# A feature-crossing recommendation tower in fp32: xk read from PSUM, single tiles split in rings, GpSimd making half of the low parts

### What does this kernel compute?

```python
e = stack([tbl_f[ids[:, f]] for f in range(39)], axis=1)        # (512, 39, 16)
x0 = xk = e
for idx, (W, b) in enumerate(params):                            # W: (39, 39 or 64, 128)
    z = relu(einsum('bhd,bkd,hks->bsd', x0, xk, W) + b[None, :, None])
    if idx != 2:
        xk = z[:, :64, :]; direct.append(z[:, 64:, :])
    else:
        direct.append(z)
z = sum(concatenate(direct, axis=1), axis=-1)
h = concatenate([z, dense_ctx], axis=1)
h = relu(h @ W_top1 + b_top1); h = relu(h @ W_top2 + b_top2); y = h @ W_top3
```

### Which lines change?

- xk is no longer copied to SBUF. ScalarE first writes direct01, then applies bias and relu from z back into z in PSUM: first the maps into the other half of the partitions, then in place, six activations one after the other. VectorE's products of layers 1 and 2 read their second operand from z of the layer before; the first group of the next layer 0 waits on TensorE for the last product of layer 1.
- Split tiles: 8 single tiles in each of layers 1 and 2 instead of 3 pairs (6 tiles); each is one tile of its pair, the other stays whole. High parts have a ring of 2, low parts a ring of 3.
- Low parts: GpSimd makes those of 4 tiles in each layer, VectorE those of the other 4 and of the stacked tile, two groups after the product; TensorE's pass over a low part follows two groups after the tile's high passes.
- GpSimd's gathers are interleaved with its low parts, about one gather for each group of the loop.
- The idle transposes of TensorE ahead of the first real transposes: 27 instead of 56. Some banks and semaphores are renamed to suit.

```diff
-SPLIT = {0: (), 1: ((4, 5), (10, 11), (14, 15)), 2: ((4, 5), (10, 11), (14, 15))}
+
+SPLIT = {0: {},
+         1: {1: "pool", 3: "dve", 5: "pool", 7: "dve", 9: "pool", 11: "dve", 13: "pool", 15: "dve"},
+         2: {1: "pool", 3: "dve", 5: "pool", 7: "dve", 18: "pool", 9: "dve", 11: "pool", 13: "dve"}}
 P_RING, B_RING = 8, 4
+H_RING, L_RING = 2, 3
...
-IDLE_TURNS = 56
+IDLE_TURNS = 27
+GATHERS_FIRST = 18
...
+            def lows_of(run, n):
+
+                g = run.groups[n]
+                for k, t in enumerate(g.tiles):
+                    if pool_low(g.layer, t):
+                        user = run.nth_back(cut, n, k, L_RING)
+                        if user:
+                            pool.wait_ge(s_low_pass, run.count(cut, *user))
+                        pool.wait_ge(s_high, run.count(split, n, k))
+                        pool.tensor_tensor(low[:, g.low_slot[k], :], prod[:, g.slot + k, :],
+                                           high[:, g.high_slot[k], :].bitcast(F32), ALU.subtract
+                                           ).then_inc(s_low_pool, 1)
+
+            gather(0, [f for f in range(F) if f not in small])
+            pool.wait_ge(s_turned, D // 4)
+            gather(1, range(GATHERS_FIRST))
+            first, rest = len(apart(layer(0, 0))), F - GATHERS_FIRST
+            over = len(prologue) - first
+            for n in range(len(prologue)):
+                lows_of(Run(prologue), n)
+                if n >= first:
+                    gather(1, range(GATHERS_FIRST + rest * (n - first) // over,
+                                    GATHERS_FIRST + rest * (n + 1 - first) // over))
+            first = max(TURN_AT) + 1
+            over = len(body) - first
+            for bt in range(BT - 1):
+                for n in range(len(body)):
+                    lows_of(Run(body, bt), n)
+                    if n >= first and bt + 2 < BT:
+                        if n == first:
+                            pool.wait_ge(s_turned, (bt + 2) * (D // 4))
+                        gather(bt + 2, range(F * (n - first) // over, F * (n + 1 - first) // over))
+            for n in range(len(tail)):
+                lows_of(Run(tail, BT - 1), n)
 
 
...
                         act.wait_ge(s_tile, tiles)
                     if l == 2:
                         relu(z[2], slice(0, P), c).then_inc(s_read[2], 1)
-                    else:
-                        relu(xk[l + 1][maps, :], maps, c)
-                        mm = relu(xk[l + 1][rest, :], maps, c)
+                        continue
+                    if c == 0 and (not isinstance(b, int) or b):
+                        act.wait_ge(s_sum01, b)
+                    relu(direct01[rest if l == 0 else maps, :], rest, c).then_inc(s_read[l], 1)
                 if l == 2:
                     return
+
+                for c in range(CH):
+                    act.wait_ge(s_read[l], b * CH + c + 1)
+                    relu(z[l][rest, :], maps, c).then_inc(s_doubled[l], 1)
+                for c in range(CH):
+                    act.wait_ge(s_doubled[l], b * CH + c + 1)
+                    mm = relu(z[l][maps, :], maps, c)
                 mm.then_inc(s_xk[l + 1], 1)
-                if not isinstance(b, int) or b:
-                    act.wait_ge(s_sum01, b)
-                for c in range(CH):
-                    mm = relu(direct01[rest if l == 0 else maps, :], rest, c)
-                mm.then_inc(s_read[l], 1)
 
...
-                    if is_cut(g):
-                        act.wait_ge(s_prod, run.products(n))
-                        user = run.back(n, lambda u, k: is_cut(u) and k == len(u.tiles) - 1)
-                        if user:
-                            act.wait_ge(s_tile, run.tiles(*user))
-                        if is_split(g):
-                            rows = ROWS[l][g.tiles[0]]
-                            act.activation(high[0:rows], prod[0:rows, g.slot:g.slot + 2, :], ACT.Copy
+                    for k, t in enumerate(g.tiles):
+                        if split(l, t):
+                            act.wait_ge(s_prod, run.products(n))
+                            user = run.nth_back(split, n, k, H_RING)
+                            if user:
+                                u = run.same(user[0])
+                                act.wait_ge(s_high_pass, run.count(split, *user))
+                                if pool_low(u.layer, u.tiles[user[1]]):
+                                    act.wait_ge(s_low_pool, run.count(pool_low, *user))
+                                else:
+                                    act.wait_ge(s_low_dve, run.count(dve_low, *user))
+                            act.activation(high[:, g.high_slot[k], :], prod[:, g.slot + k, :], ACT.Copy
                                            ).then_inc(s_high, 1)
-                        else:
-                            act.activation(stack[0:MAPS, :], prod[0:MAPS, g.slot + 1, :], ACT.Copy
-                                           ).then_inc(s_high, 1)
+                        elif stacked(l, t):
+                            act.wait_ge(s_prod, run.products(n))
+                            user = run.nth_back(cut, n, k, L_RING)
+                            if user:
+                                act.wait_ge(s_low_pass, run.count(cut, *user))
+                            act.activation(low[0:MAPS, g.low_slot[k], :], prod[0:MAPS, g.slot + k, :], ACT.Copy
+                                           ).then_inc(s_stack, 1)
 
...
             def low_part(run, n):
 
                 g = run.same(n)
-                rows = ROWS[g.layer][g.tiles[0]]
-                dve.wait_ge(s_high, run.cuts(n))
-                if is_split(g):
-
-                    dve.tensor_tensor(low[0:rows], prod[0:rows, g.slot:g.slot + 2, :],
-                                      high[0:rows].bitcast(F32), ALU.subtract).then_inc(s_low, 1)
-                else:
-                    dve.tensor_tensor(stack[MAPS:P, :], prod[0:MAPS, g.slot + 1, :],
-                                      stack[0:MAPS, :].bitcast(F32), ALU.subtract).then_inc(s_low, 1)
+                for k, t in enumerate(g.tiles):
+                    if not dve_low(g.layer, t):
+                        continue
+                    dst = low[:, g.low_slot[k], :]
+                    if split(g.layer, t):
+                        user = run.nth_back(cut, n, k, L_RING)
+                        if user:
+                            dve.wait_ge(s_low_pass, run.count(cut, *user))
+                        dve.wait_ge(s_high, run.count(split, n, k))
+                        dve.tensor_tensor(dst, prod[:, g.slot + k, :], high[:, g.high_slot[k], :].bitcast(F32),
+                                          ALU.subtract).then_inc(s_low_dve, 1)
+                    else:
+                        dve.wait_ge(s_stack, run.count(stacked, n, k))
+                        dve.tensor_tensor(dst[MAPS:P, :], prod[0:MAPS, g.slot + k, :], dst[0:MAPS, :].bitcast(F32),
+                                          ALU.subtract).then_inc(s_low_dve, 1)
 
             def groups(run):
+                lows_made = 0
                 for n, g in enumerate(run.groups):
+                    if g.layer and g.tiles[0] == 0:
+
+                        for m in range(lows_made, n):
+                            low_part(run, m)
+                        lows_made = n
                     l, b, size = g.layer, run.block(n), len(g.tiles)
                     rows = ROWS[l][g.tiles[0]]
                     dst = prod[0:rows, g.slot:g.slot + size, :]
...
                         in0 = x0rep[:, g.tiles[0]:g.tiles[0] + size, :]
-                        in1 = xk[l][:]
+                        in1 = z[l - 1]
                     in1 = in1.unsqueeze(1).broadcast_to((rows, size, COLS))
                     dve.tensor_tensor(dst, in0, in1, ALU.mult).then_inc(s_prod, 1)
                     if run.prologue and n == 2:
                         low_weights()
-                    if (n or not run.prologue) and is_cut(run.same(n - 1)):
-                        low_part(run, n - 1)
+                    for m in range(lows_made, n - LOW_LAG + 1):
+                        low_part(run, m)
+                        lows_made = m + 1
                     if not run.prologue and l == 2 and g.tiles == GROUPS[l][0]:
                         sum01(b)
...
@@ -1014,34 +1118,46 @@
                 g = run.groups[n]
                 l = g.layer
                 for k, t in enumerate(g.tiles):
-                    r, w, what = ROWS[l][t], w_at[l, t], kind(l, t)
-                    start = t == GROUPS[l][0][0]
-                    if what == "whole":
-                        mm = contract(l, raw(l, t, r), prod[0:r, g.slot + k, :], start, False)
-                    elif what == "stack":
-                        pe.wait_ge(s_high, run.cuts(n))
-                        contract(l, w_stack_low[:, w, :], stack[0:r, :], False, False)
-                        pe.wait_ge(s_low, run.cuts(n))
```

(164 more changed lines are left out.)

23 lines of the change are left out of this document (11 added, 12 removed).

### What did one profiled run look like?

One profiled execution on the slowest core, in us unless ns is written; L12 is line 12 of the kernel. 1 busy time (PEld: TensorE's weight loads), 2 busy tenths in 40 slices (PEclk: granted clock), 3 DMA queues, 4 the chain that ended last, 5 costly groups with the idle time before them and its releaser, 6 DMA issues.

```text
span 704.8 us, 6635 instructions
## 1 busy us (share of the span) xinstructions
PE 675.2 (96%) x2012; PEld 363.2 (52%) x2012; DVE 596.2 (85%) x351; ACT 205.9 (29%) x230; POOL 218.5 (31%) x143
## 2 busy tenths in 40 slices
PE   6788989999999999999999999999999999899997
PEld 5743444555455545555455545555555545354455
DVE  7667759998899889989999989988999997987581
ACT  1133133322242224222432225313322243123221
POOL 6378860068888100088688000000000000000000
PEclk9898999999999999999999999999999999999999
DMA  7699967996599539974799449962998269900000
GB/s 206 174 229 231 237 207 168 233 220 173 138 230 234 177 98 236 234 216 133 156 232 234 148 132 234 236 195 82 226 233 257 76 161 234 237 17 1 0 0 2
DMA packets 50501, 120.99 MB, mean 172 GB/s; under 512 B 11346, under 2 KB 22956, under 8 KB 50373
## 3 DMA queue, kind: packets, MB, share of 16 engines
q1 hardware_dynamic: 42951, 115.88, 66.0%
q10 hardware_dynamic: 3212, 3.77, 1.7%
q0 software_dynamic: 4320, 1.11, 1.6%
HBM read 118.17 MB, written 4.91 MB: 175 GB/s over the span
## 4 chain that ended last, share of the span: by engine, by line
PE 81%; DMA 11%; SPq 3%; DVE 3%; issue 1%; ACT 0%; DVEq 0%; ACTq 0%
PE banks L999 75%; DMA x0b<-x_dram 6%; DMA x0rep<-in_tbl_dram 2%; DMA x_dram<-turned 2%; DVE prod L896 2%; DMA x0rep<-x_dram 2%; PE banks L1086 1%; PE banks L951 1%; SPq L462 1%; PE banks L1080 1%; SPq L409 1%; PE banks L1079 1%; PE banks L956 1%; DVE low L852 1%; SPq L455 0%
## 5 line engine op out<-in xcount | busy, mean ns | idle before, releaser
L999 PE MATMUL banks<-prod,w_whole 128*128 128x512 f32 (+1 forms) x1056 | 472.3, 599 | 6.5 <-DVE prod L896 6.5
L896 DVE TENSOR_TENSOR prod<-x0rep,xk 128x2048 f32<-128x2048 f32 (+1 forms) x161 | 360.1, 2274 | 30.8 <-ACT xk L659 14.6
L999 PEld LDWEIGHTS banks<-prod,w_whole 128*128 128x128 f32 (+1 forms) x1056 | 201.4, 192 | 235.1 <-issue 225.7
L557 POOL DMA_INDIRECT emb<-in_tbl_dram,ids_sb x135 | 217.6, 1612 | 168.1 <-PE banks L956 114.0
L695 ACT ACTIVATE high<-prod 128x2048 fp32r<-128x2048 f32 x48 | 91.7, 1910 | 220.0 <-DVE prod L896 134.3
L852 DVE TENSOR_TENSOR low<-prod,high 128x2048 fp32r<-128x2048 f32 x48 | 109.9, 2289 | 29.1 <-ACT high L695 29.0
L999 PE MATMUL banks<-high,w_high 128*128 128x512 f32 x192 | 76.9, 481 | 0.0
L659 ACT ACTIVATE xk<-banks,bias 64x512 f32<-64x512 f32 x64 | 43.7, 683 | 91.5 <-PE banks L999 91.0
L896 DVE TENSOR_TENSOR prod<-x0b,x0a 117x2048 f32<-117x2048 f32 (+1 forms) x28 | 56.6, 2022 | 9.5 <-DMA x0b<-x_dram 9.5
L999 PE MATMUL banks<-high,w_low 128*128 128x512 f32 x192 | 59.6, 392 | 0.0
L999 PE MATMUL banks<-low,w_high 128*128 128x512 f32 x192 | 52.2, 394 | 7.2 <-DVE low L852 7.2
(11 more groups left out here) (78 smaller groups left out, 185.8 us busy)
## 6 DMA issues: line engine op xcount, KB each, us to landing
x0rep<-x_dram SPq DMA_DIRECT2D x312, 256.0 KB, 9.6
x0b<-x_dram SPq DMA_DIRECT2D x49, 468.0 KB
x0a<-x_dram SPq DMA_DIRECT2D x7, 468.0 KB
emb<-in_tbl_dram,ids_sb POOLq DMA_INDIRECT x135
x_dram<-turned SPq DMA_DIRECT2D x12, 156.0 KB
w_whole<-in_L_rec_w_dram SPq DMA_DIRECT2D x4, 256.0 KB, 3.3
x0rep<-in_L_rec_w_dram SPq DMA_DIRECT2D x6, 128.0 KB, 3.4
w_cols<-in_L_rec_w_dram ACTq DMA_DIRECT2D x1, 760.5 KB
```

Source lines behind the costliest of these rows:

```text
L557: pool.indirect_dma_start(emb[:, f, :], None, tables[f], bass.IndirectOffsetOnAxis(ap=column(f), axis=0)).then_inc(s_gather, 16)
L896: dve.tensor_tensor(dst, in0, in1, ALU.mult).then_inc(s_prod, 1)
L999: mm = pe.matmul(z[l][:, cols], weights, data[:, cols], start=start, stop=stop)
```

### What were the times without the change?

| | us |
|---|---|
| median of 3 (lowest to highest) | 704.98 (703.99 to 706.94) |
| the profiled execution: its own time | 706.57 |
| its span in the trace | 704.8 |
| PE busy | 675.2 (96%) |
| DVE busy | 596.2 (85%) |
| ACT busy | 205.9 (29%) |
| POOL busy | 218.5 (31%) |
| 248 to 322 us: PE / DVE / ACT / POOL busy | 74.0 / 67.5 / 23.0 / 18.4 |
| 0 to 105 us: PE / DVE / ACT / POOL busy | 85.7 / 70.6 / 25.6 / 72.3 |

### Did it help?

The edit cost 1.8% of the run time.

The changed kernel took 717.83 us (median of 4, 715.07 to 722.45), the kernel before 705.2 us on the same chips: a ratio of 1.0184, 95% interval 1.0152 to 1.0216. The profiled execution took 715.07 us, its span is 713.3 us.

What follows compares the result with a forecast made beforehand. TensorE was taken to set the loop's pace, so its work per block and new waits count. Terms -11 - 3.5 + 5 + 2 - 2 = -9.5 gave about 695.5 us, range 684 to 711.

Steps and rivals of the forecast that it cites:

- the forecast's list of what is added: Later xk: about +2 us on the path, so +5 over seven layer 1 to 2 transitions and +2 in the first block.
- The saving per split tile: In the loop, 1.72 us whole against 1.36 split; four more split tiles a block save 1.4 us, about -11 over 8 blocks.
- the idle transposes: At the start, 29 of 56 go, worth 4 us, of which 3.5 counted since gathers may land a little later.
- The longer way to xk: First block, layer 1 to layer 2: three more activations before the first product, +2 us, as nothing fills the gap.
- shorter waits for low parts: In the first block, TensorE's waits for low parts shrink and give about 2 us back.
- GpSimd as the strongest way to the other side: Low parts above about 5 us, or behind gathers, cost TensorE 2.5 us more a block: about 715 us; no separate chance.

### Why was the prediction wrong?

The prediction was 695.5 us, a gain of 9.5; the kernel went from 705.2 to 717.8 us, a loss of 12.6.

- **The main cause of the loss is ScalarE's order.** The change splits one tile in most groups, so TensorE needs a high part from ScalarE in most groups of layers 1 and 2. ScalarE works in program order, and the evacuation of the next block's layer 0, 3.75 us long, stands in the middle of layer 2 ahead of the high part of tile 18: that tile's product was done at 198.7 us, its high part began at 201.59, when the evacuation had ended. TensorE waits 2.1 us (1.5 in some blocks) for it, in six blocks. In five of them it then waits about 0.6 us at tile 9, whose high part stands behind the stacked tile's copy, and that copy waits for a place in the ring of low parts. With that evacuation moved four groups later and each evacuation done bank by bank, the kernel took 704.76 us, ratio 1.0000 to the kernel before (0.9970 to 1.0030): all of the loss came back, and in the profiled executions 12.3 of the 13.2 us came back in the stretch from layer 1's stacked tile to layer 2's, over six blocks. The move alone took the 2.1 us wait away and gave 4.7 us; bank by bank alone left the wait as it was and gave 2.0 us, which is not clear of noise. The wait at tile 9 stayed at 0.4 to 0.9 us with the evacuation moved, which points to the ring; a ring of more places was not tried.
- **The step that failed** is the forecast's list of what is added. It followed xk to the first product of layer 2 and priced that at 0.7 us of wait in each of seven transitions, +5 us; TensorE waited there 0.2 us by the trace (about 0.35 from start to start), in four of them. It had no term for the high parts behind the other evacuation, and the stretch in which they stand, from the stacked tile of layer 1 to that of layer 2, so became 2.67 us longer, +16.0 us in six blocks. That evacuation is not new: before, at this place, it also took 4 us, but only the stacked tile and, later, a pair stood behind it, with three whole tiles of 1.7 us each to cover them.
- **The saving per split tile was right**: a whole tile takes 1.71 us, a tile's high passes 0.91 and its low pass 0.46, 1.37 together, so four more split tiles save 1.4 us a block, about 11 us. Three of the four lie in that stretch. Even with the evacuation moved and done bank by bank that stretch takes about what it did before (44.09 us in five blocks, 44.17 before): the 1.0 us saved there is spent on the wait at tile 9, 0.4 to 0.5 us as shown and 0.65 to 0.8 from start to start, and on other waits too short to be listed. How much of the 11 us a kernel without any such wait would show was not tried.
- **The start and the first block**: 3.5 us were counted for the idle transposes, and the first product's matmul starts 2.9 us earlier (35.71 against 38.58 us). It is given back at once: the raw weights land no earlier, ScalarE starts on the high weights at 40.8 us against 40.3, and VectorE waits 2.84 us for ScalarE's part of the weights and has 16 low weights to make instead of 12 ahead of its next product. So TensorE waits 3.76 us within layer 0 of the first block, where the kernel before had no wait, and layer 1's first matmul starts at 63.16 us against 59.40. The longer way to xk, forecast at 2 us in the first block, is 1.2 of that (a wait of 4.67 us against 3.47). The 2 us that shorter waits for low parts were to give back came to 0.5 (2.95 us against 1.25 and 2.19).
- **GpSimd as the strongest way to the other side** was the wrong rival. Its low part takes 2.48 us on average, half of the 5 us that would have been too slow; no wait of TensorE from 120 to 600 us ends with it, and with all low parts on VectorE the kernel took 746.8 us. By the Trainium skill, page "GPSIMD Engine Reference", section "3.1 Elementwise — side-by-side cycle accounting", a two-input fp32 add of 2048 columns takes GpSimd 1.96 times as long as VectorE; here the subtraction of 1024 columns, where neither holds up the other, is 2.38 against 1.22 us, 1.95 times, so the trace agrees.
- **xk in PSUM** costs more by itself than was foreseen: the kernel before with that part alone took 719.8 us. TensorE waits to overwrite z until layer 1's last product has read it, and the stretch from layer 1's stacked tile to layer 2's is 1.37 us longer in six blocks. In the full change that product was done 2.7 us before TensorE came, and there is no such wait.

The clock adds little in the profiled executions: TensorE fell to its lower clock once in the loop of the changed kernel (last section) and once in that of the kernel before, after its 3.3 us wait (0.66 of full speed from 604 to 609 us). The four executions of the changed kernel took 715.1, 716.5, 719.2 and 722.5 us with mean granted clocks of 0.983, 0.981, 0.981 and 0.974; the slowest has the lowest, but only the first of them is in the trace, so what slowed it is not shown.

What stays open: why one gather of GpSimd starts 8.5 us late in the fourth block, which holds up a low part, then a high part, then TensorE for 1.2 to 3.5 us, in every profile in which GpSimd makes low parts. It comes once in each of these profiles and is too small to be the main cause, and what holds the gather was not tried.

### What carries over to other kernels?

When a step becomes a per-tile dependency of the engine that sets the pace, read the whole queue of the engine that makes it: an old block of 4 us that cost nothing becomes a wait in every round. A price per tile is only a gain if the inputs arrive on time, so look for the longest piece of in-order work ahead of each input, and move that piece to where the pacing engine has work that does not need this queue. Undo parts one by one with care: here one part alone cost as much as the whole, by a wait that the whole does not have.

### What did the runs show of the hardware?

**VectorE's subtraction waits for GpSimd's; its product with an operand in PSUM does not.** In the changed kernel with layer 0's evacuation moved four groups later and each evacuation done bank by bank, GpSimd's and VectorE's subtractions in the timeline:

```profile
199.70 2.40 POOL L622 TENSOR_TENSOR low<-prod,high 128x1024 fp32r<-128x1024 f32 x1 [0.80 <-ACT high L780]
...
200.42 2.76 DVE L947 TENSOR_TENSOR low<-prod,high 128x1024 fp32r<-128x1024 f32 x1
```

VectorE's takes 1.22 us elsewhere; here it began inside GpSimd's and ended 1.08 us after it, as if it had waited for the end. In the changed kernel between 110 and 640 us, 19 of 55 such subtractions began inside one of GpSimd's, and all 19 ended 1.08 to 1.13 us after it: nine of them took 2.1 to 2.6 us, the others began late enough to lose less than 0.1. The 36 others average 1.22. VectorE's products, with one operand in SBUF and one in PSUM, are not held: 82 of them overlap one of GpSimd's subtractions and 56 do not, and both kinds average 2.28 us. The Trainium skill, page "SBUF — State Buffer", section "🔬 SBUF: two separate sides", has the shared port pair as an exclusive lock when VectorE has two SBUF inputs and GpSimd reads SBUF; the trace agrees.

**With one operand of VectorE's products in PSUM the gathers are faster.** With xk in PSUM and nothing else changed, the mean gather of GpSimd fell from 1.61 to 1.13 us, while VectorE's products stayed at 2.27 to 2.29 us.

**TensorE's clock fell after some of its waits.** Stretches of the changed kernel (length, busy time and count of PE, PEld, DVE, ACT, POOL, then granted clock, DMA share, GB/s):

```profile
510.00:519.00 9.00, 7.79 (x24) 4.15 (x22) 9.00 (x7) 6.22 (x9) 2.38 (x1) 1.00 1.03 234
519.00:525.00 6.00, 5.29 (x12) 3.26 (x13) 3.83 (x4) 3.33 (x4) 2.37 (x1) 0.72 1.03 234
525.00:540.00 15.00, 15.00 (x47) 8.34 (x46) 15.00 (x8) 1.59 (x3) 2.37 (x1) 1.00 1.04 233
```

After the 1.93 us wait at 519.71 the granted clock averaged 0.72 for 6 us, so part of it was at 1.2 GHz; after the same wait at 202.70 it did not fall (1.00 from 202 to 214 us). With all low parts on VectorE the waits at tile 18 were 2.6 to 3.1 us long, and the clock fell at all six of them, to means of 0.62 to 0.79 over 8 or 9 us, which is part of that kernel's 29 us. Near the end it was 0.51 from 701 to 703 us, and the last two tiles took 5.1 us to the next matmul, against 3.5 before.
